# Router logits summed per channel on VectorE, the scalars' fetch moved to the sync queue, orders arranged anew

## The edit

The router's logits were sums of products on TensorE in which one column of sums (pooled channels, the bias' share, the sums of o) was broadcast over 128 columns and multiplied with the router's weights. Now VectorE multiplies the weights with each column of sums and adds the results channel by channel into `terms`, and TensorE adds `terms` over the channels by one product with ones for each image. `vec`, the vector of scalars, was fetched from ScalarE's queue once the first quarter of x had landed; now it is fetched from the sync queue between x's second and third quarters. In ScalarE's prologue the copy of the queries' weights stands ahead of the first high part. The lists are arranged anew: lanes of scores and fills, side jobs, the prologue, the tiles that VectorE adds (26 sums before and after), the merge of the fourth block (VectorE before, GpSimd now), loads. The warm-up products go from 12, 2, 8, 1 to 13, 1, 6, 1. Of the lists the diff shows `SIDE` of the second image and the prologue; `WORK`, `ACT_WORK`, `POOL_WORK` and `LOADS` have their entries moved in the same way.

```diff
 SCORE_PARTS = [(kt, part) for kt in range(KT) for part in range(4 if kt < WHOLE else 3)]
-LANES = ("SSSSFSSSSFSSSFSSSSSSFSSSFFSSSSSFSF", "FSFSSSFSSSSFSSSSSFSFSSSSSFSSFSSSSS")
+LANES = ("SSSSSFSSSFSSSSSFSSFSSSSSFSFSSFSSSF", "FSFSSSFSSSSFSSSSFSSSSFSSFSSSSSFSSS")
 FILLS = 2 * NH * QT
...
-    {0: [("qk", 1, 5), ("proj", 0, 0), ("pv", 1, 0), ("proj", 0, 1), ("qk", 1, 6), ("proj", 0, 2), ("proj", 0, 3), ("z", 1, 0)], 1: [("router", 0, 0),
-     ("qk", 1, 7), ("pv", 1, 1), ("z", 1, 1)], 2: [("pv", 1, 2)], 3: [("z", 1, 2), ("conv1", 0, 0), ("pv", 1, 3), ("tap", 0, 0), ("proj", 1, 0),
-     ("router", 1, 0)], 4: [("last", 1, 0), ("logits", 1, 0), ("last", 1, 1), ("proj", 1, 1), ("tap", 0, 1), ("tap", 0, 2), ("tap", 0, 3),
-     ("tap", 0, 4), ("conv1", 1, 0), ("conv3", 0, 0), ("conv3", 0, 1), ("conv3", 0, 2), ("conv3", 0, 3), ("tap", 1, 0), ("tap", 1, 1), ("tap", 1, 2),
-     ("tap", 1, 3), ("tap", 1, 4), ("tap", 1, 5), ("tap", 1, 6), ("tap", 1, 7), ("tap", 1, 8), ("tap", 1, 9), ("conv3", 1, 0), ("conv3", 1, 1),
-     ("conv3", 1, 2), ("conv3", 1, 3), ("conv3", 1, 4), ("conv3", 1, 5), ("conv3", 1, 6), ("conv3", 1, 7)]},
+    {0: [("proj", 0, 0), ("pv", 1, 0), ("qk", 1, 5), ("proj", 0, 1), ("qk", 1, 6), ("proj", 0, 2), ("proj", 0, 3), ("z", 1, 0)], 1: [("qk", 1, 7),
+     ("router", 0, 0), ("pv", 1, 1), ("z", 1, 1)], 2: [("pv", 1, 2)], 3: [("z", 1, 2), ("conv1", 0, 0), ("pv", 1, 3), ("tap", 0, 0), ("proj", 1, 0)],
+     4: [("last", 1, 0), ("router", 1, 0), ("last", 1, 1), ("proj", 1, 1), ("tap", 0, 1), ("tap", 0, 2), ("tap", 0, 3), ("tap", 0, 4), ("conv1", 1, 0),
+     ("conv3", 0, 0), ("conv3", 0, 1), ("conv3", 0, 2), ("conv3", 0, 3), ("tap", 1, 0), ("tap", 1, 1), ("tap", 1, 2), ("tap", 1, 3), ("tap", 1, 4),
+     ("tap", 1, 5), ("tap", 1, 6), ("tap", 1, 7), ("tap", 1, 8), ("tap", 1, 9), ("conv3", 1, 0), ("conv3", 1, 1), ("conv3", 1, 2), ("conv3", 1, 3),
+     ("conv3", 1, 4), ("conv3", 1, 5), ("conv3", 1, 6), ("conv3", 1, 7)]},
...
-PROLOGUE = [("v", 0), ("fills", 0), ("fills", 1), ("v", 1), ("qk", 4), ("fills", 2), ("v", 2), ("fills", 3), ("fills", 4), ("qk", 5), ("fills", 5),
-            ("fills", 6), ("v", 3), ("v", 4), ("v", 5), ("qk", 6), ("fills", 7), ("v", 6), ("qk", 7), ("v", 7), ("bias", 0)]
-PROLOGUE_ACT = [("qk", 0), ("qk", 1), ("qk", 2), ("qk", 3), ("v", 0), ("v", 1), ("qk", 4), ("v", 2), ("qk", 5), ("v", 3), ("v", 4), ("v", 5), ("v", 6),
-            ("kd", 0), ("qk", 6), ("v", 7), ("kd", 2), ("qk", 7)]
-PROLOGUE_POOL = (0, 2)
-PROLOGUE_DVE = [("qk", 0), ("fills", 0), ("qk", 3), ("fills", 1), ("fills", 2), ("fills", 3), ("kd", 0), ("fills", 4), ("fills", 5), ("fills", 6),
-            ("fills", 7)]
-
-WARM = (12, 2, 8, 1, 0)
+PROLOGUE = [("v", 0), ("fills", 0), ("fills", 1), ("v", 1), ("qk", 4), ("fills", 2), ("v", 2), ("fills", 3), ("fills", 4), ("qk", 5), ("v", 3),
+            ("v", 4), ("fills", 5), ("fills", 6), ("fills", 7), ("v", 5), ("qk", 6), ("qk", 7), ("v", 6), ("v", 7), ("bias", 0)]
+PROLOGUE_ACT = [("qk", 0), ("qk", 1), ("qk", 2), ("qk", 3), ("v", 0), ("qk", 4), ("v", 1), ("v", 2), ("qk", 5), ("v", 3), ("v", 4), ("kd", 0), ("qk", 6),
+            ("v", 5), ("v", 6), ("v", 7), ("kd", 2), ("qk", 7)]
+PROLOGUE_POOL = (0,)
+PROLOGUE_DVE = [("qk", 0), ("fills", 0), ("qk", 3), ("fills", 1), ("fills", 2), ("kd", 0), ("fills", 3), ("fills", 4), ("fills", 5), ("fills", 6),
+            ("fills", 7), ("kd", 2), ("bias", 0)]
+
+WARM = (13, 1, 6, 1, 0)
...
-DVE_TILES = ((6, 7), (0, 3, 4, 5, 6), (2, 3, 4, 5), (1, 2, 5, 6, 7), (0, 1, 2, 3, 6), (0, 3, 4, 7), (3, 4, 5, 7), (0, 1, 2, 3, 5))
+DVE_TILES = ((0, 4), (0, 2, 4, 6, 7), (2, 3, 4, 5), (1, 4, 5, 6, 7), (1, 2, 4, 5, 6), (2, 3, 5, 6), (2, 5, 6, 7), (1, 2, 3, 4, 5))
-MERGE = ("pool", "pool", "pool", "dve", "dve", "dve", "dve", "none")
+MERGE = ("pool", "pool", "pool", "pool", "dve", "dve", "dve", "none")
...
         wrp = sb("wrp", [P, CC, E])
-        share = sb("share", [P, 1])
...
         MIXED = E - 2 + 1
-        DVE_SET, CONSTS_SET = 5, 13
+        TERMS = (CC + 1, CC + 1 + BLOCKS - 1 + 2)
+        DVE_SET, CONSTS_SET = 5, 12
...
@@ -669,6 +669,8 @@
             for f in range(4):
                 load_x(0, f)
+                if f == 1:
+                    sp.dma_start(vec[:, :], vecs).then_inc(norm_loaded, 16)
             for at in (C, 0):
                 sp.dma_start(w_stage[:, :, at:at + P], wqkv[:, :, at:at + P]).then_inc(w_first_loaded[at], 16)
...
@@ -918,22 +920,8 @@
                         for c in range(CC):
                             last = nc.tensor.matmul(bank[:, oc:oc + 1], wp[:, c, oc * P:oc * P + P], vec[:, V_QKVB + 4 + c:V_QKVB + 5 + c], start=(c == 0), stop=(c == CC - 1))
                 elif kind == "router":
-                    pe.wait_ge(rest_loaded, 16 * 2)
-                    pe.wait_ge(consts_set, CONSTS_SET)
-                    if i == B - 1:
-                        pe.wait_ge(base_ready, 1)
-                    else:
-                        pe.wait_ge(pooled, i + 1)
-                    sums = pool_base if i == B - 1 else pool2
-                    for c in range(CC):
-                        nc.tensor.matmul(bank[:, 0:E], sums[:, c:c + 1].to_broadcast([P, P]), wr[:, c, :], start=(c == 0), stop=False)
-                    last = nc.tensor.matmul(bank[:, 0:E], share[:, 0:1].to_broadcast([P, P]), rbias[:, :], start=False, stop=(i < B - 1))
-                    if i == B - 1:
-                        pe.wait_ge(read["comp"], 1)
-                        pe.wait_ge(osum_ready, BLOCKS - 1)
-                        for c, n in ((0, 0), (0, 1), (1, 0)):
-                            nc.tensor.matmul(bank[:, 0:E], osum[:, c, n:n + 1].to_broadcast([P, P]), wrp[:, c, :], start=False, stop=False)
-                        return
+                    pe.wait_ge(terms_added[i], TERMS[i])
+                    last = nc.tensor.matmul(bank[:, 0:E], ones[:, :], terms[:, i, :], start=True, stop=True)
                 elif kind == "comp":
...
@@ -979,14 +967,6 @@
                                             start=(k == 0), stop=(k == TAPS - 1))
                 if k == TAPS - 1:
                     last.then_inc(filled["conv2"], 1)
-
-            def last_logits():
-
-                bank = place(("router", B - 1, 0))
-                for n in range(2):
-                    pe.wait_ge(o_last_norm, n + 1)
-                    last = nc.tensor.matmul(bank[:, 0:E], osum[:, PAIRS - 1, 1 + n:2 + n].to_broadcast([P, P]), wrp[:, PAIRS - 1, :], start=False, stop=(n == 1))
-                last.then_inc(filled["router"], 1)
...
@@ -1227,14 +1205,12 @@
                 nc.scalar.activation(x_norm[:, c, px(hf)], xs[0][:, c, px(hf)], ACT.Identity, bias=gbi[:, c:c + 1], scale=gsc[:, c:c + 1]).then_inc(x0_norm_by_act, 1)
-            act.wait_ge(x_loaded[0][0], 16)
-            nc.scalar.dma_start(vec[:, :], vecs).then_inc(norm_loaded, 16)
             act.wait_ge(w_first_loaded[C], 16)
             nc.scalar.activation(w_part(w_hi[:, :, :], W_KEYS), w_part(w_stage, W_KEYS), ACT.Copy).then_inc(w_hi_ready, 1)
+            act.wait_ge(w_first_loaded[0], 16)
+            nc.scalar.activation(w_part(w_hi[:, :, :], W_QUERIES), w_part(w_stage, W_QUERIES), ACT.Copy).then_inc(w_hi_ready, 1)
             act.wait_ge(aff, 3)
             high_part(0, 0, x0_high)
-            act.wait_ge(w_first_loaded[0], 16)
-            nc.scalar.activation(w_part(w_hi[:, :, :], W_QUERIES), w_part(w_stage, W_QUERIES), ACT.Copy).then_inc(w_hi_ready, 1)
             high_part(0, 1, x1_high)
             norm_by_act(0, 0)
...
@@ -1379,6 +1355,8 @@
                     if f == 3:
                         dve.wait_ge(read["proj"], 4 * i + 4)
                         nc.vector.reduce_sum(pool2[:, :], pool4[:, :, :], AX.X).then_inc(pooled, 1)
+                        dve.wait_ge(pooled, 1)
+                        pooled_terms(i, pool2)
                 elif kind == "conv3":
                     n, tile = divmod(f, 4)
                     oc, hf, part = tile // NH, tile % NH, columns(i, n)
@@ -1397,11 +1375,34 @@
                 dve.wait_ge(z_moved[f], 64 * i + 64)
                 nc.vector.reciprocal(zc[:, f % 2, :], zc[:, f % 2, :]).then_inc(rz_ready, 1)
+            added_terms = [0] * B
+
+            def add_term(i, weights, scalar):
+
+                so_far = added_terms[i]
+                wait(dve, terms_added[i], so_far)
+                if so_far:
+                    nc.vector.scalar_tensor_tensor(out=terms[:, i, :], in0=weights, scalar=scalar, in1=terms[:, i, :],
+                                                   op0=ALU.mult, op1=ALU.add).then_inc(terms_added[i], 1)
+                else:
+                    nc.vector.tensor_scalar(terms[:, i, :], weights, scalar, None, ALU.mult).then_inc(terms_added[i], 1)
+                added_terms[i] += 1
+
+            def pooled_terms(i, sums):
+
+                dve.wait_ge(rest_loaded, 16 * 2)
+                for c in range(CC):
+                    add_term(i, wr[:, c, :], sums[:, c:c + 1])
```

(49 more changed lines are left out.)

## What the kernel has to compute

```python
# per image: 256 channels, 32 x 32 pixels, 4 heads of 64
xn = group_norm(x, gn_w, gn_b)                      # 32 groups of 8 channels
q, k, v = split(einsum('oc,bchw->bohw', qkv_w, xn) + qkv_b)
attn = softmax(einsum('bhdm,bhdn->bhmn', q, k) / 8)
x = x + proj_w @ (attn . v) + proj_b                # attention block
rw = sigmoid(x.mean(axis=(2, 3)) @ router_w.T + router_b)   # 8 experts
W = einsum('be,eoihw->boihw', rw, experts)          # weights of each image
h = relu(bn1(conv1x1(x, W1)))                       # 256 -> 64
h = relu(bn2(conv3x3(h, W2)))                       # 64 -> 64
out = relu(bn3(conv1x1(h, W3)) + x)                 # 64 -> 256
```

## Where the time went without the edit

| | |
|---|---|
| time, median of 3 runs | 229.9 us (228.48 to 230.3) |
| the profiled execution's own time | 229.47 us |
| its span on the slowest core (core 6) | 227.6 us; the eight cores 225.8 to 227.6 |
| granted TensorE clock, mean of core 6 | 0.983 |
| TensorE busy | 216.7 us, 95% |
| VectorE busy | 188.9 us, 83% |
| ScalarE busy | 124.3 us, 55% |
| GpSimd busy | 105.5 us, 46% |
| DVE and PE busy in 12 to 37 us, clock 0.88 | 17.53 and 24.58 us of 25 |
| DVE and PE busy in 37 to 65 us | 26.85 and 27.68 us of 28 |
| DVE and PE busy in 65 to 87 us | 21.73 and 21.91 us of 22 |
| DVE and PE busy in 129 to 154 us | 21.98 and 25.00 us of 25 |
| DVE and PE busy in 188 to 205 us | 11.94 and 17.00 us of 17 |

### Profiler output for the unedited kernel

The page is one execution under the profiler, slowest core; times in us unless marked ns, Lnnn a source line. Parts: engine busy times, 40 slices in busy tenths (PEclk is TensorE's granted clock), DMA queues, the critical chain, the costliest instruction groups (busy, mean ns, idle before and its releaser), DMA issues.

```text
span 227.6 us, 3812 instructions; the slowest of 8 cores (225.8 to 227.6 us)
## 1 busy us (share of the span) xinstructions
PE 216.7 (95%) x1296; PEld 133.5 (59%) x1296; DVE 188.9 (83%) x334; ACT 124.3 (55%) x239; POOL 105.5 (46%) x86
## 2 busy tenths in 40 slices
PE   7789999999999999999999999999999999999890
PEld 7667687836735736787558435683573654384360
DVE  2563977999999998599959895999999999568973
ACT  2095548924956962797149302781590785002864
POOL 7117103793937974889204921285087151500310
PEclk9958999999999999999999999999999999999999
DMA  5694002001000012000014410010040100100055
GB/s 112 154 178 159 4 0 60 8 4 60 4 1 1 3 47 64 1 4 0 1 50 112 127 48 3 8 57 4 2 101 13 47 0 1 46 3 0 1 184 186
DMA packets 8835, 10.58 MB, mean 47 GB/s; under 512 B 2736, under 2 KB 5104, under 8 KB 8816
## 3 DMA queue, kind: packets, MB, share of 16 engines
q1 hardware_dynamic: 8672, 10.33, 16.6%
q10 hardware_dynamic: 144, 0.01, 0.0%
HBM read 8.15 MB, written 2.13 MB: 45 GB/s over the span
## 4 chain that ended last, share of the span: by engine, by line
PE 80%; DVE 9%; DMA 4%; ACT 2%; issue 2%; POOL 1%; ACTq 0%; DVEq 0%; POOLq 0%
PE S L1058 22%; PE R L830 11%; PE S L1037 7%; DVE mx L1305 7%; PE R L1016 6%; PE S L1039 5%; PE S L1041 5%; PE R L911 4%; DMA vec<-in_vecs_dram 3%; PE S L820 2%; PE S L830 2%; PE S L978 2%; PE R L978 2%; DVE psum_d L438 2%; PE R L949 2%
## 5 line engine op out<-in xcount | busy, mean ns | idle before, releaser
L1305 DVE TENSOR_REDUCE mx<-R 128x1 f32<-128x512 f32 x120 | 73.2, 680 | 5.7 <-PE R L1016 5.4
L1137 ACT ACTIVATE prob<-S 128x512 f32<-128x512 f32 x128 | 65.1, 608 | 6.0 <-PE S L1045 5.0
L1058 PE MATMUL S<-prob,V 128*64 128x512 f32 x256 | 56.9, 595 | 0.0
L1039 PE MATMUL S<-q_hi,k_lo 64*128 64x512 f32 x128 | 46.5, 394 | 0.0
L1016 PE MATMUL R<-k_hi,q_hi 64*128 64x512 f32 x120 | 44.2, 414 | 0.2
L1058 PEld LDWEIGHTS S<-prob,V 128*64 128x64 f32 x256 | 18.2, 137 | 34.4 <-issue 33.4
L1037 PE MATMUL S<-q_hi,kd_hi 64*128 64x512 f32 x96 | 38.1, 430 | 0.0
L438 POOL TENSOR_TENSOR psum_p<-psum_p,prob 128x1024 f32<-128x1024 f32 x13 | 34.0, 2617 | 1.2 <-ACT prob L1137 0.6
L1041 PE MATMUL S<-q_lo,kd_hi 64*128 64x512 f32 x96 | 33.1, 392 | 0.0
L438 POOL TENSOR_TENSOR psum_p<-prob 128x1024 f32<-128x1024 f32 x8 | 19.6, 2450 | 16.7 <-ACT prob L1137 16.7
L703 POOL TENSOR_TENSOR o<-o,rz 128x512 f32<-128x512 f32 x7 | 10.5, 1507 | 31.2 <-DMA rz<-z_dram 31.2
(11 more groups left out here) (219 smaller groups left out, 387.0 us busy)
## 6 DMA issues: line engine op xcount, KB each, us to landing
ex_early<-in_experts_dram SPq DMA_DIRECT2D x6, 352.0 KB, 3.5
rz<-z_dram SPq DMA_DIRECT2D x14, 128.0 KB, 2.9
xin<-in_x_dram SPq DMA_DIRECT2D x4, 256.0 KB, 4.8
x<-in_x_dram SPq DMA_DIRECT2D x4, 256.0 KB, 7.0
out_dram<-prob SPq DMA_DIRECT2D x3, 256.0 KB, 2.7
out_dram<-prob SPq DMA_DIRECT2D x6, 128.0 KB, 2.3
V<-in_experts_dram SPq DMA_DIRECT2D x2, 352.0 KB, 3.5
prob<-in_wqkv_dram SPq DMA_DIRECT2D x4, 128.0 KB, 5.7
```

What stands on the lines that cost most here:

```text
L1039: last = nc.tensor.matmul(s_bank(g, kt, a), k_lo[own(a), p, keys], q_hi[own(a), p, px(hf)], start=False, stop=False, skip_group_check=True)
L1058: last = nc.tensor.matmul(pv_bank(BLOCKS * i + b)[own(a), :], V[:, i, b // NH, kt, a * D:a * D + D], prob[:, s % PBUF, a, :], start=(kt == ...
L1137: nc.scalar.activation(prob[:, s % PBUF, a, :], s_bank(BLOCKS * i + s // KT, s % KT, a), ACT.Exp, scale=D ** -0.5).then_inc(exp_done, 1)
L1305: nc.vector.reduce_max(mx[:, g % 2, nh, QT * a + q:QT * a + q + 1], place(("fill", 0, number)), AX.X).then_inc(max_read, 1)
```

## A guess before measuring

It took the kernel as bound by TensorE, busy in 95% of the span, with VectorE pacing only about 54 to 86 us. Start 0.7, tail 0.7 and middle 0.4 summed to 1.8 us: 229.9 to 228.1, range 225.8 to 230.1.

## Timing with the edit

The kernel now needs 1.1% less time.

The changed kernel took 227.05 us (median of 4 runs, 226.74 to 227.31) against 229.51 us (4 runs, 228.48 to 230.3), a ratio of 0.9893 with a 95% interval of 0.986 to 0.9926: faster by 2.5 us, or by 1.7 to 3.2 us within the interval. The slowest core's span fell from 227.6 to 225.5 us. The four executions of the kernel before were on the long side of what it takes elsewhere: 228.52 us in the median of 31 and 228.56 us in that of 21 further ones, beside which the changed kernel was not run. Against those its 227.05 us is 1.5 us less and not 2.5.

A forecast was written before the change was run, and what follows sets the result against it.

The forecast's parts named there:

- the start: Ahead of the first products: scalars land before the variance, first high part near 10.5 instead of 11.4 us; 0.7 us gained.
- the middle: First image's router products shrink by about 0.4 us on a full TensorE; a merge of sums leaves VectorE for GpSimd.
- the clock stays low after that as before: At the start: the earlier first high part was to leave TensorE's low clock unchanged; no gain counted for it.
- The tail: Second image's router: one product of about 0.15 us replaces three, ending near 203.3 instead of 204.0 us; 0.7 us gained.
- The new lanes and orders I count as nothing: Rearranged lists of the engines: no gain or loss entered in the sum.
- The strongest way to the other side: Reordered adds and short operations delay VectorE's row maxima, or GpSimd's merge delays a divisor: 231.5 us; over 1% slower 0.07.

## Looking back

### Why the prediction was right, and where it erred

The forecast was 228.1 us, 1.8 us less than before; measured were 227.05 us and 2.5 us less. Direction and range held, and the main cause is the one named first, the start. With its two edits alone (the scalars fetched from the sync queue, the queries' weights copied ahead of the high part) the kernel before took 227.33 in place of 228.52 us (ratio 0.9939), and the changed kernel without them stood at 0.9984 of before, against 0.9893 with them. That the sum came near is partly luck: the start gave more than forecast and the middle lost instead of gaining, and the lists, counted as nothing, made up for what the new router cost.

- **The start, forecast at 0.7 us, measured at 1.4 by the ratio and 1.2 by the medians.** The first product did come 0.8 us earlier. The step that failed is "the clock stays low after that as before". On six of eight cores TensorE had run the first products at about half clock after idling ahead of them; in the changed kernel one core did. Holding the clock by more warm-up products, with nothing earlier, gave 0.4 us (0.9981). The forecast also saw only the first product. The copy of the queries' weights, moved ahead of the high part, frees VectorE's queue for the second channels' scales as well, 0.6 us earlier in the traces. The earlier fetch without that order gave 0.5 us (0.9979), both together 1.4.
- **The tail, forecast at 0.7 us, measured at 0.6** from the last values to TensorE's end (24.19 to 23.57 us). That one product behind the last term takes the place of the old products was right for the changed lists. With the new router and the old lists it was 0.2 us (23.97), so the router alone does not bring it.
- **The middle, forecast at 0.4 us gained, measured as a loss.** The first image's router product is shorter by 0.5 us, yet from the 4th to the 6th block's values the median core took 1.0 us more. There TensorE now comes to the first image's projection without the query and key product that used to cover its wait for divisors fetched from DRAM.
- **"The new lanes and orders I count as nothing" is the second step that failed.** With the new router alone and the old lists the kernel was slower by 2.5 us (1.011). Its trace shows three more operations on a VectorE that sets the pace (0.5 us) and, on three cores, a mixing of weights that took 3.0 to 3.1 us beside an add of GpSimd in place of 0.94. With lists, merge and warm-up changed as well it stood at 0.9984, so these were worth 2.9 us. Which of them, and which entries of the lists, was not taken apart, and the lists without the new router were not run.
- **The strongest way to the other side was real in its first half.** From the 5th to the 6th block's values the short operations cost 0.5 us with the old lists, and the larger cost came through the held mixing, which the forecast had not named. The merge on GpSimd held no divisor back.

The parts don't add up to 2.5 us by measurement. The start's 1.4 us and the 0.4 us of all the rest (an interval from 1.0 gained to 0.3 lost) make 1.8, at the edge of the full change's interval of 1.7 to 3.2 us. The medians of the cores in the profiled executions show 1.4 us, and 227.05 against the 228.52 us of 31 other executions of the kernel before 1.5. All three lie below 2.5 us. Which is nearest to the true size stays open, and so does what parts the rest has.

### What to carry to other kernels

Ahead of the first real product look for two things at once: what its operands wait for, and whether TensorE has idled long enough to begin at half clock; a transfer of 14 KB that landed 2.4 us behind the variance it is used with brought both here. When an engine's queue is in order, moving one operation of another engine can free a second chain behind it, and here that was a good part of the gain. Work shifted from a full engine to one that is nearly full is paid for at places far from where it is saved, so such a shift needs the order of the lists redone, and its price is read with the lists held fixed.

### What the runs showed of the hardware

- A write of 4 KB to DRAM in the middle of the kernel took from 2.4 to 4.4 us on the eight cores. Between the issue of `z_dram` and the transfer that waits for it lay 4.4 us on core 2 of the changed kernel and 2.6 us on core 4, and TensorE's stretch from the 4th to the 5th block's values was 19.7 and 18.3 us there:

```profile
113.74 0.59 SPq L639 DMA_DIRECT2D z_dram<-zc  x1
118.14 1.08 SPq L642 DMA_DIRECT2D rz<-z_dram  x2
```

```profile
114.56 0.59 SPq L639 DMA_DIRECT2D z_dram<-zc  x1
117.19 1.46 SPq L642 DMA_DIRECT2D rz<-z_dram  x2
```

  Why was not found out.
- An add of 128 x 1024 elements on GpSimd (2.35 to 3.0 us) holds a VectorE operation with two inputs that starts beside or behind it until it is over: 3.38 us where 1.26 was the median, and 3.14 for 0.94. A shift of VectorE's work by 0.6 us decided which operation was hit, and on three of eight cores the stretch around it grew by 3.0 to 4.2 us.
- More warm-up kept the clock at 1.00 on all cores between 12 and 19 us and brought the first products' end 0.9 us forward, of which 0.4 us reached the time.
